# Last table's rows of tiles 2 to 15 fetched as 128 one-row transfers, issued by SyncE with the row number in a register

## The diff under test

The last table's rows (table 25) of tiles 2 to 15 are no longer gathered by GpSimd, which now issues 25 indirect transfers for each of these tiles. SyncE loads the row numbers into registers, 16 at a time, and issues 128 transfers of one row (360 bytes) for each tile, for tile t + 2 ahead of the store of the hidden tile t - 1. The row numbers come as an array of their own (`catl`, 16 x 128), and VectorE clamps them as it does the other indices. Spill and ScalarE's second sum of squares wait for these rows also. Two small tiles of statistics share one tile with the row numbers.

```diff
+    ROW_TILES = range(2, TILES)
+    LOADS = 16
...
+        late = sb("late", [PT, (M2 + M3) * N2 * BN])
+        h2_stats = late[:, 0:M2 * N2 * BN].rearrange("p (m i) -> p m i", m=M2)
+        h3_stats = late[:, M2 * N2 * BN:].rearrange("p (m i) -> p m i", m=M3)
+        row_index = late[0:TILES, 0:PT].bitcast(i32)
...
         def rest_landed(t):
-            return 16 * (NT - NA) * (t // SLOTS + 1)
+            return sum(16 * (NT - NA - (u in ROW_TILES)) for u in range(t % SLOTS, t + 1, SLOTS))
+
+        def rows_landed(t):
+            return sum(16 * PT for u in range(t % SLOTS, t + 1, SLOTS) if u in ROW_TILES)
...
+            sp.dma_start(row_raw, catl).then_inc(s_raw[1], 16)
...
+            def single_rows(t):
+
+                for i in range(0, PT, LOADS):
+                    _, at_rows = nc.values_load_multi_w_load_instructions(
+                        row_index[t:t + 1, i:i + LOADS], engines=[mybir.EngineType.SP], min_val=(NT - 1) * V,
+                        max_val=NT * V - 1, skip_runtime_bounds_check_because="VectorE has clamped them")
+                    for r, row in enumerate(at_rows):
+                        sp.dma_start(nat[i + r:i + r + 1, t % SLOTS, (NT - 1) * E:NT * E],
+                                     table_rows[bass.ds(row, 1), :]).then_inc(s_rows[t % SLOTS], 16)
...
             def spill(t):
...
+                if t in ROW_TILES:
+                    sp.wait_ge(s_rows[s], rows_landed(t))
...
                     sp.wait_ge(s_yfill, turned(u - SLOTS))
                     numerical(u)
+                if u in ROW_TILES:
+                    if u < SLOTS:
+                        sp.wait_ge(s_rowix, 1)
+                    single_rows(u)
                 if READS <= t < READS + BACK:
                     turned_out(t)
                 if t:
                     h_out(t - 1)
...
-                for f in range(NT):
+                for f in range(NT - 1 if t in ROW_TILES else NT):
                     nc.gpsimd.indirect_dma_start(
...
                     act.wait_ge(s_rest_in[s], rest_landed(t))
+                    if t in ROW_TILES:
+                        act.wait_ge(s_rows[s], rows_landed(t))
...
+                if i == 1:
+                    v.tensor_copy(row_f, row_raw)
+                    link(v.tensor_scalar(row_wrap, row_raw, 0.0, float(V), ALU.is_lt, ALU.mult))
+                    link(v.tensor_tensor(row_f, row_f, row_wrap, ALU.add))
+                    link(v.tensor_scalar(row_f, row_f, 0.0, float(V - 1), ALU.max, ALU.min))
+                    v.tensor_scalar(row_index[:, :], row_f, float((NT - 1) * V), None, ALU.add).then_inc(s_rowix, 1)
```

More of the change, by code:

```diff
@@ L1, in wide_cross_mlp @@
-def wide_cross_mlp(nc, cat, num, table, vec, const, w1t, w2t, w3t, w3n, out):
+def wide_cross_mlp(nc, cat, num, table, vec, const, w1t, w2t, w3t, catl, w3n, out):
     from contextlib import ExitStack
@@ L37, in wide_cross_mlp @@
     SLOTS = 6
+    ROW_TILES = range(2, TILES)
+    LOADS = 16
+    assert min(ROW_TILES) >= 2
     SHIFT = 4
@@ L128, in wide_cross_mlp @@
         held = [*(nat[:, 2 + i, :].bitcast(f16).rearrange("p (s k r) -> p s k r", s=2, k=KT) for i in range(BACK)), *xT]
+        late = sb("late", [PT, (M2 + M3) * N2 * BN])
+        h2_stats = late[:, 0:M2 * N2 * BN].rearrange("p (m i) -> p m i", m=M2)
+        h3_stats = late[:, M2 * N2 * BN:].rearrange("p (m i) -> p m i", m=M3)
+        row_index = late[0:TILES, 0:PT].bitcast(i32)
+        row_raw, row_f, row_wrap = (nat[0:TILES, SLOTS - 1, 3 * TILES * NT + j * PT:3 * TILES * NT + (j + 1) * PT]
+                                    for j in range(3))
+        row_raw = row_raw.bitcast(i32)
         vec_sb = sb("vec_sb", [PT, vec.shape[1]])
@@ L169, in wide_cross_mlp @@
         h1_stats = sb("h1_stats", [PT, M1, TILES * BN])
-        h2_stats = sb("h2_stats", [PT, M2, N2 * BN])
-        h3_stats = sb("h3_stats", [PT, M3, N2 * BN])
         mvy = sb("mvy", [PT, KT, 2])
@@ L237, in wide_cross_mlp @@
         s_dve = sem("s_dve")
-        s_index = sem("s_index")
+        s_index, s_rowix = sem("s_index"), sem("s_rowix")
+        s_rows = [sem(f"s_rows{s}") for s in range(SLOTS)]
         s_pad = sem("s_pad")
@@ L714, in _ @@
                 n = t.stop - t.start
-                dve.wait_ge(s_raw[i], 16)
+                dve.wait_ge(s_raw[i], 16 * (i + 1))
                 v.tensor_copy(ixf[:, t, :], raw[:, t, :])
@@ L1537 @@
         "w1t": weights(L0_rec_w1, twins=True), "w2t": weights(L0_rec_w2), "w3t": weights(L0_rec_w3),
+        "catl": np.ascontiguousarray(cat[:, nt - 1].reshape(-1, P)),
         "w3n": np.ascontiguousarray(np.asarray(L0_rec_w3).reshape(-1, P, L0_rec_w3.shape[1]).transpose(1, 0, 2)),
```

## What the kernel has to compute

```python
emb = emb_tables[jnp.arange(NT)[None, :], categorical_input]   # B x 26 x 90, f32
x = jnp.concatenate([emb.reshape(B, -1), numerical_input], axis=1)   # B x 2353
h = _bn(relu(x @ w1.T + b1), g1, be1)      # 1024
h = _bn(relu(h @ w2.T + b2), g2, be2)      # 512
h = h @ w3.T + b3                          # 256
xc = x
for i in range(3):
    s = xc @ cross_alphas[i]
    xc = xc * s[:, None] + cross_bias[i] + xc
z = _bn(jnp.concatenate([xc, h], axis=1), bn_g, bn_b)
return sigmoid(z @ wf.T + bf)
```

## The kernel as it stood

| | us |
|---|---|
| time, median of 3 (lowest, highest) | 690.8 (690.64, 690.91) |
| profiled execution, its own time | 689.76 |
| its span in the trace | 687.6 |
| TensorE busy in the span | 629.0 (91%) |
| GpSimd busy | 429.1 (62%) |
| VectorE busy | 480.0 (70%) |
| ScalarE busy | 306.1 (45%) |

### Profiler output for the unedited kernel

One profiled execution on the slowest core, in us unless ns is written; L12 is line 12 of the kernel. 1 busy time (PEld: TensorE's weight loads), 2 busy tenths in 40 slices (PEclk: granted clock), 3 DMA queues, 4 the chain that ended last, 5 costly groups with the idle time before them and its releaser, 6 DMA issues.

```text
span 687.6 us, 21713 instructions
## 1 busy us (share of the span) xinstructions
PE 629.0 (91%) x9486; PEld 566.8 (82%) x9486; DVE 480.0 (70%) x1386; ACT 306.1 (45%) x516; POOL 429.1 (62%) x439
## 2 busy tenths in 40 slices
PE   0049898999999999999999999999899999999997
PEld 0039897999999999999999999999899985544447
DVE  5779365757683856667486947557675788979894
ACT  0069353436434643554465346425443553434521
POOL 6777777777777777777777777777774000323360
PEclk9998999999999999999999999999999999999996
DMA  8973444454554545364544544545433058575730
GB/s 282 402 211 38 108 66 110 42 138 68 111 101 78 135 47 139 40 140 70 109 71 50 133 104 77 113 70 112 70 42 55 33 208 327 193 262 221 273 166 3
DMA packets 26082, 86.29 MB, mean 125 GB/s; under 512 B 10081, under 2 KB 10500, under 8 KB 21508
## 3 DMA queue, kind: packets, MB, share of 16 engines
q0 software_dynamic: 13312, 19.20, 25.3%
q1 hardware_dynamic: 12676, 65.72, 24.7%
HBM read 59.45 MB, written 25.43 MB: 123 GB/s over the span
## 4 chain that ended last, share of the span: by engine, by line
PE 70%; POOL 14%; issue 5%; DVE 5%; DMA 4%; ACT 1%; SPq 0%; DVEq 0%; ACTq 0%
PE acc L1218 16%; PE acc L1220 16%; PE acc L1219 16%; POOL nat L444 14%; DMA arena<-w1t 4%; PE yb L1286 4%; PE tp L1241 3%; PE tp L1218 2%; PE tp L1220 2%; PE tp L1219 2%; PE side L1249 1%; DVE mx_w L696 1%; PE side L1248 1%; PE acc L1297 1%; DVE spread L890 1%
## 5 line engine op out<-in xcount | busy, mean ns | idle before, releaser
L444 POOL DMA_INDIRECT nat<-table,index x416 | 395.3, 950 | 129.0 <-issue 126.2
L1218 PE MATMUL acc<-xT_sb,arena 128*128 128x128 f16 x2304 | 405.7, 220 | 7.8 <-DVE xT_sb L766 4.6
L1220 PE MATMUL acc<-xT_sb,arena 128*128 128x128 f16 x2304 | 405.9, 220 | 0.0
L1219 PE MATMUL acc<-xT_sb,arena 128*128 128x128 f16 x2304 | 405.8, 220 | 0.0
L1218 PEld LDWEIGHTS acc<-xT_sb,arena 128*128 128x128 f16 x2304 | 229.4, 100 | 9.7 <-DVE arena L774 5.4
L1219 PEld LDWEIGHTS acc<-xT_sb,arena 128*128 128x128 f16 x2304 | 226.7, 98 | 1.9
L1220 PEld LDWEIGHTS acc<-xT_sb,arena 128*128 128x128 f16 x2304 | 226.8, 98 | 0.0
L500 ACT ACTIVATE arena<-acc,vec_sb,iv_h 128x128 f32<-128x128 f32 x128 | 57.7, 457 | 176.4 <-PE acc L1298 174.6
L836 DVE SCALAR_TENSOR_TENSOR yb<-spread,vec_sb,yb 128x256 f32<-128x256 f32 x304 | 126.3, 480 | 3.1 <-DVE iv_hp L781 1.6
L452 POOL TENSOR_TENSOR arena<-arena 128x512 f16<-128x512 f32 x16 | 26.5, 1658 | 108.9 <-ACT arena L640 108.9
L699 DVE TENSOR_SCALAR bound<-tiny 128x1 f32<-128x1 f32 x38 | 5.9, 156 | 112.2 <-PE tiny L1304 91.1
(11 more groups left out here) (298 smaller groups left out, 886.5 us busy)
## 6 DMA issues: line engine op xcount, KB each, us to landing
x_spill<-nat SPq DMA_DIRECT2D x10, 1176.5 KB, 5.8
arena<-w1t SPq DMA_DIRECT2D x4, 2048.0 KB, 18.9
h_spill<-arena SPq DMA_DIRECT2D x16, 512.0 KB, 3.9
nat<-table,index POOLq DMA_INDIRECT x416, 3.5
arena<-h_spill SPq DMA_DIRECT2D x3, 2048.0 KB, 8.1
xt_spill<-xT_sb SPq DMA_DIRECT2D x4, 1216.0 KB
nat<-xt_spill SPq DMA_DIRECT2D x4, 1216.0 KB, 7.0
w_raw<-x_spill SPq DMA_DIRECT2D x4, 1176.5 KB, 5.5
```

The costliest lines, as they stand in the source:

```text
L444: nc.gpsimd.indirect_dma_start(nat[:, s, f * E:(f + 1) * E], None, table_rows, bass.IndirectOffsetOnAxis(ap=index[:, t, f:f + 1], axis=0), ...
L1218: mm(out, w(0), x(0), start=first, stop=False)
L1219: mm(out, w(0), x(1), start=False, stop=False)
L1220: return mm(out, w(1), x(0), start=False, stop=last)
```

## On the chip

New time over old: 1.6638, so slower.

| | before | after |
|---|---|---|
| time, median of 3 (us) | 690.8 | 1149.04 (1148.88 to 1150.05) |
| ratio to before | | 1.6638 (95%: 1.6605 to 1.667) |
| span of the profiled execution (us) | 687.6 | 1147.9 |
| TensorE busy (us, share of the span) | 629.0 (91%) | 656.2 (57%) |
| GpSimd busy (us, share of the span) | 429.1 (62%) | 417.3 (36%) |

The chain of waits of the changed kernel, by engine and by line (page, part 4). L375 is the one-row transfer, L371 the register load; both are SyncE's queue (SPq). Before, the chain was mostly TensorE's matmuls, and GpSimd's gathers from 396 to 525 us.

The account below looks back on a forecast made before the run. The prediction took SyncE's queue of one-row transfers to set the pace: 42 us start, 14 x 61.4 = 860 us of issues, 4 us landing and 159 us remainder gave 1,065 us, range 860 to 1,280 us.

Parts of the forecast that it names:

- GpSimd's gathers had come to set the pace from 400 us on: Mid-kernel, a tile's 26 gathers take 32.5 us against TensorE's 31.1; with 25, 3 to 4 us of TensorE idle go.
- the price is one per transfer: On SyncE's queue, each of 1,792 transfers costs one issue, about 0.32 us, whatever its bytes or rows.
- a one-row transfer costs about what one of 128 rows does: On SyncE's queue, a one-row issue was put at about 0.32 us, two in a row starting 0.36 us apart.
- without any cost of registers: Case with SyncE's row transfers at 0.36 us each and registers free: 850 us for the kernel.
- the registers cost three instructions of 0.04 us for each row: On SyncE, register load and address arithmetic estimated as three instructions of 0.04 us, making 0.48 us per row.
- The sum for a tile: SyncE's forecast time for one tile's 128 rows at 0.48 us each, issue and registers together: 61.4 us.
- the register term: Register load and address arithmetic on SyncE for each row, estimated at three instructions of 0.04 us.
- the issue term: SyncE's issue of each one-row transfer, forecast at 0.36 us from one start to the next.
- The start (42 us): SyncE was to begin on tile 2's rows after the first spill, at 41.7 us.
- the end as a whole: After tile 15's rows are issued: 4 us until they land, then 159 us to the kernel's end.
- The way to the other side: Rival: a SyncE row issue with registers costs 0.2 us or less, 26 us per tile, hides; 687 us; faster 0.07.

## Review

### Why the prediction held, and where its terms were off

The main cause: SyncE issues 1,792 one-row transfers one after another, and with the registers that name the rows each tile holds its queue for 67.3 us ((984.9 - 42.2) / 14), where TensorE needs 31.1 us for a tile. In those 943 us the queue waits for no other engine, and the chain of waits holds nothing but the queue; TensorE waits 242 us for the sum of squares behind the rows and 199 us behind a tile's copy to DRAM, which stands in the same queue. So the span is made of 14 such periods and of what stands before and behind them: 42 + 943 + 163 = 1,148 us. When 128 neighbouring rows came as one transfer in the same place, with the same wait, the kernel took 685.45 us; with 128 transfers whose row numbers were constants it took 788.7 us. So of the 463 us between 685.45 and 1149.0, the 128 issues per tile alone bring 103 us, and the registers on top of them 360 us. This split counts the time that the queue has in hand with the issues.

- That GpSimd's gathers had come to set the pace from 400 us on, and that one gather fewer would give back 3 to 4 us: right in mechanism. With one transfer in place of the 128 rows, TensorE's 3.3 us of idle time between 400 and 525 us vanished and the kernel took 685.45 us against 690.1 for the kernel before beside it, 4.65 us less (ratio 0.9934, 95% 0.9907 to 0.996). In the changed kernel nothing of this is to be seen.
- That the price is one per transfer, and not per byte or row: right. With constant row numbers, 128 transfers of one row for each tile gave 788.7 us, 64 transfers of two rows 685.9 us, at 252 and 253 ns for an issue. The one-row transfers brought the hardware queue two more packets each (16,292 against 12,676 before), yet all its packets kept the DMA engines busy for about the same time: 15.2% of 1147.9 us is 174 us, 24.7% of 687.6 us before is 170 us. The Trainium skill, Perfetto Trace Analysis, section "Summary: the profiler window per engine type", says that such a DMA instruction's interval is the wait for and the work of the descriptor generator, not the movement of data. By that rule the issue's length is what the queue pays for, and the trace agrees: 0.23 us for 360 bytes, 0.32 us for 1,176 KB.
- That a one-row transfer costs about what one of 128 rows does, 0.32 us and 0.36 from start to start: too dear. It took 0.225 us, or 0.27 with the gap behind it; alone, without register work between, 0.315 us from one to the next. So without any cost of registers the kernel took 788.7 us, where the prediction had 850.
- That the registers cost three instructions of 0.04 us for each row, 0.12 us: this term was mis-sized, and is the largest error. The arithmetic and the move with the gaps behind them took 0.14 us of a 0.41 us row. The loads were counted there as one more instruction of 0.04 us; in fact a load of 16 registers takes 1.25 us in the median, and the first load of a tile about 3.3 us, right behind the queue's large transfers: 7 x 1.25 + 3.3 = 12 us for each tile, 0.094 us for each row.
- The sum for a tile was 61.4 us; it is 128 x 0.41 = 52.5 us for the rows, 12 us for the loads, and 2.8 us for the other transfers and the gaps, which the sum had left out, 67.3 us. The 6 us too few, 14 times, are the 83 us by which 1,065 us lies under 1,148. That the number came so close is in part luck: the register term was 15 us per tile too small and the issue term 12 us too large, and over 14 tiles either alone is 160 us or more. The start (42 us) was right, and so was the end as a whole: 4 us to the landing and 159 us behind it were forecast, 1.2 and 162 us were measured.
- The way to the other side, where an issue with its registers costs 0.2 us or less and hides: its condition did not hold (0.41 us and the loads), but its mechanism did. With pairs of rows in each transfer and no registers a tile's transfers took SyncE about 20 us, and the kernel took 685.9 us.
- What was not foreseen, and does not set the time: TensorE idles for 20 to 49 us at a time, and from 174 us to the end of the row transfers its granted clock was 0.70 to 0.78 over an iteration, part of it at the lower of its two levels, 1.2 GHz, where it had been 1.00. It was busy for 656.2 us in place of 629.0; up to 985 us none of its work stands in the chain of waits.
- Order is not the cause. With both stores issued ahead of the rows the kernel took 1155.2 us, 6 us more and not less.
- Only what goes beyond the time in hand costs. With only every second tile's rows fetched one by one the kernel took 733.5 us: half of the transfers cost 43 us of 458, since two tiles of TensorE's work (62.2 us) hid most of the 71.6 us from one batch to the next.

### What to carry to other kernels

Price a queue by its number of issues against the time it has in each period: below that time the transfers were free (20 us of 31), above it the excess was paid in every period. An estimate from the sums above: with 14 periods of 34.3 us the queue would just end at the 685 us of the kernel with one transfer (42 + 480 + 163); with constant row numbers a period took 41.6 us, 7.3 us more, and 14 times that is the 103 us. For transfers whose place comes from a register, add the load of the registers and the arithmetic, which came on top here with the time in hand already used up (360 us). And before work is moved to an idle queue, ask how much it can win where it leaves: here 4.65 us.

### What the runs showed of the hardware

- A load of registers from SBUF on SyncE took 0.79 us for 8 and 1.25 us for 16 in the median, which would be 0.335 us and 0.057 us for each register (an estimate from the two medians, 0.792 and 1.249). Right behind the queue's large transfers the first load of a tile took longer: 1.9 to 3.8 us for 16, 3.3 us on average, and about 2.0 us for 8 in nine of 14 tiles. What makes it longer was not tried. The Trainium skill, Runtime: NRT & Kernel Launch, section "Instruction fetch mechanics", puts a load of registers, which that page takes from HBM, at about 200 ns for each register even in bulk. For most loads here the measurement decides, 0.078 us for each of 16; the first loads of a tile, 0.21 us for each of 16 and 0.25 us for each of 8, lie near the page's figure.
- An issue of one row took 0.225 us where other instructions of the queue stood between two issues, and 0.252 us in the median, 1.16 at most, where issue followed issue. What holds the second kind back was not tried.
